# Gate and up products of two integer feed-forwards as two float32r products on a split x

## What was changed

The integer weights of gate and up stay unscaled (as float32r); the factor 1/127 moves into the silu and into the multiply, which becomes a `scalar_tensor_tensor`. For each block ScalarE writes `xhi`, a copy of x rounded to float32r, and GpSimd writes `xlo = x - xhi`; two buffers of each. Every gate and up product becomes two float32r products into the same bank. The weights of layer 4's attention move into the space of an expert's weights to make room. The diff, cut to its core:

```diff
+QSCALE = 1.0 / 127.0
-        ... ACT.Copy, scale=1.0 / 127.0).then_inc(self.copied, 1)
+        ... ACT.Copy, scale=1.0 if n % 3 < 2 else QSCALE).then_inc(self.copied, 1)
...
+                xhi, xlo = ([ph.sb(f"{n}{i}", [P, BLK], F32R) for i in range(2)] for n in ("xhi", "xlo"))
...
+                        def lower_part(b):
+                            pool.wait_ge(xhi_ready, b + 1)
+                            if b >= 2:
+                                pool.wait_ge(up_done, (b - 1) * HT)
+                            nc.gpsimd.tensor_tensor(xlo[b % 2][:, :], xcols(b), xhi[b % 2][:, :].bitcast(F32), ALU.subtract).then_inc(xlo_ready, 1)
...
                         fetch(3)
                         add_rows(2)
                         add_rows(3)
+                        lower_part(0)
                         root(2)
+                        lower_part(1)
                         root(3)
+                        lower_part(2)
+                        lower_part(3)
...
+                        lower_part(NBLK)
                         root(NBLK + 1)
                         add_bias(0)
                         scale(0)
+                        lower_part(NBLK + 1)
                         root(NBLK + 2)
...
                         def gate_up(n):
-                            pe.wait_ge(xf_ready, b + 1)
+                            pe.wait_ge(xhi_ready, b + 1)
+                            pe.wait_ge(xlo_ready, b + 1)
...
-                            nc.tensor.matmul(gate_bank[n][:, :], wguT[:, 0, bass.ts(f, P)], xcols(b), start=True, stop=True).then_inc(gate_done, 1)
+                            nc.tensor.matmul(gate_bank[n][:, :], wguT[:, 0, bass.ts(f, P)], xhi[b % 2][:, :], start=True, stop=False)
+                            nc.tensor.matmul(gate_bank[n][:, :], wguT[:, 0, bass.ts(f, P)], xlo[b % 2][:, :], start=False, stop=True).then_inc(gate_done, 1)
...
-                            nc.tensor.matmul(up_bank[n][:, :], wguT[:, 1, bass.ts(f, P)], xcols(b), start=True, stop=True).then_inc(up_done, 1)
+                            nc.tensor.matmul(up_bank[n][:, :], wguT[:, 1, bass.ts(f, P)], xhi[b % 2][:, :], start=True, stop=False)
+                            nc.tensor.matmul(up_bank[n][:, :], wguT[:, 1, bass.ts(f, P)], xlo[b % 2][:, :], start=False, stop=True).then_inc(up_done, 1)
...
+                        def upper_part(b):
+                            act.wait_ge(xf_ready, b + 1)
+                            if b >= 2:
+                                act.wait_ge(up_done, (b - 1) * HT)
+                            nc.scalar.activation(xhi[b % 2][:, :], xcols(b), ACT.Copy).then_inc(xhi_ready, 1)
...
-                            nc.scalar.activation(sg[n % 2], gate_bank[n][:, :], ACT.Silu).then_inc(silu_done, 1)
+                            nc.scalar.activation(sg[n % 2], gate_bank[n][:, :], ACT.Silu, scale=QSCALE).then_inc(silu_done, 1)
...
                                 copy_x(TURN_AT.index(c))
+                                upper_part(TURN_AT.index(c))
...
                         silus(1)
+                        upper_part(3)
                         silus(2)
                         for b in range(NBLK):
                             copy_x(NBLK + b)
+                            upper_part(NBLK + b)
...
-                            nc.vector.tensor_tensor(hid[b % 2][:, f, :], up_bank[n][:, :], sg[n % 2], ALU.mult).then_inc(hid_done, 1)
+                            nc.vector.scalar_tensor_tensor(hid[b % 2][:, f, :], up_bank[n][:, :], QSCALE, sg[n % 2], ALU.mult, ALU.mult).then_inc(hid_done, 1)
```

More of the change, by code:

```diff
@@ L7 @@
 BF16 = mybir.dt.bfloat16
+F32R = mybir.dt.float32r
 I32 = mybir.dt.int32
@@ L103, in scalar @@
         dst = wguT[:, n % 3, :] if n % 3 < 2 else wdT[:, :, :].rearrange("p f d -> p (f d)")
-        self.nc.scalar.activation(dst, self.banks[n % len(self.banks)][:, 0:HID], ACT.Copy, scale=1.0 / 127.0).then_inc(self.copied, 1)
+        self.nc.scalar.activation(dst, self.banks[n % len(self.banks)][:, 0:HID], ACT.Copy, scale=1.0 if n % 3 < 2 else QSCALE).then_inc(self.copied, 1)
 DI, DS, DC, DR = 256, 16, 4, 8
@@ L1765, in piece @@
                     return wall[:, at - n:at]
-                wqkv3 = ph.sb("wqkv3", [P, 3, P])
-                bwide = ph.sb("bwide", [P, 3 * P])
-                wo3, bow = (ph.sb(n, [P, P]) for n in ("wo3", "bow"))
+                w0 = E.w0[:, :, :].rearrange("p i f -> p (i f)")
+                wqkv3, bwide = w0[:, 0:3 * P].rearrange("p (i d) -> p i d", d=P), w0[:, 3 * P:6 * P]
+                wo3, bow = w0[:, 6 * P:7 * P], w0[:, 7 * P:8 * P]
                 flat = lambda a: a.rearrange("p k d -> p (k d)")
@@ L1791, in layer1_phases @@
                                         "normed", "row_turned", "xf_ready"))
+                xhi_ready, xlo_ready = (ph.sem(n) for n in ("xhi_ready", "xlo_ready"))
                 (q_done, k_done, v_done, q_ready, k_ready, v_ready, scored, mx_ready, lowered, ex_ready, tot_ready, rtot_ready, pr_ready,
@@ L1905, in _ @@
                         scale(1)
+                        lower_part(NBLK + 2)
                         root(NBLK + 3)
@@ L1908, in _ @@
                         scale(2)
+                        lower_part(NBLK + 3)
                         add_bias(3)
@@ L2332, in _ @@
                         copy_x(2)
+                        upper_part(2)
                         for g in range(NG):
@@ L2707, in program @@
         S.one_col = S.ones
-        S.ffn = {layer: (ph.sb(f"wguT{layer}", [P, 2, HID]), ph.sb(f"wdT{layer}", [P, HT, P])) for layer in FFN_LAYERS}
+        S.ffn = {layer: (ph.sb(f"wguT{layer}", [P, 2, HID], F32R), ph.sb(f"wdT{layer}", [P, HT, P])) for layer in FFN_LAYERS}
         S.slot = ph.sb("slot", [P, TILES], U32)
```

## The computation

```python
def _L2_ffn_ref(x, w_gate, w_up, w_down):      # _L3_ffn_ref is the same
    SCALE = 1.0 / 127.0                        # DIM = 128, HIDDEN = 384
    wg, wu, wd = (w.astype(x.dtype) * SCALE for w in (w_gate, w_up, w_down))
    gate = jnp.einsum('bsd,hd->bsh', x, wg)
    up = jnp.einsum('bsd,hd->bsh', x, wu)
    h = jax.nn.silu(gate) * up
    return jnp.einsum('bsh,dh->bsd', h, wd)
```

## Where the time went without the edit

| | |
|---|---|
| time, median of 3 (lowest to highest) | 690.63 us (690.53 to 692.45) |
| profiled execution: its own time, its span | 693.34 us, 691.6 us |
| granted TensorE clock, mean of the profiled execution | 0.959 of full |
| busy TensorE, VectorE, ScalarE, GpSimd | 86%, 65%, 57%, 53% of the span |
| gate products (L2105) | 48 records, 26.3 us, mean 631 ns |
| up products (L2116) | 48 records, 25.5 us, mean 612 ns |

### Its profile

The page is one execution under the profiler, slowest core; times in us unless marked ns, Lnnn a source line. Parts: engine busy times, 40 slices in busy tenths (PEclk is TensorE's granted clock), DMA queues, the critical chain, the costliest instruction groups (busy, mean ns, idle before and its releaser), DMA issues. The chain is left out here.

```text
span 691.6 us, 9343 instructions
## 1 busy us (share of the span) xinstructions
PE 594.5 (86%) x3108; PEld 395.4 (57%) x3108; DVE 452.7 (65%) x824; ACT 391.9 (57%) x806; POOL 369.3 (53%) x290
## 2 busy tenths in 40 slices
PE   6999887799898997787596859896999989898877
PEld 2433444355454554565455647895889767555546
DVE  6797689989899895872555588442325756354642
ACT  3689799869899673544579736221212346323350
POOL 0688598979999882776500354849205710112220
PEclk9999699999999999999799989998999999999999
DMA  4044153445567412000510011406012100000002
GB/s 120 4 112 68 25 117 76 113 113 132 123 123 139 110 30 69 0 1 8 172 29 1 8 30 28 136 31 174 20 39 72 32 1 1 0 1 0 1 0 62
DMA packets 45674, 40.14 MB, mean 58 GB/s; under 512 B 12168, under 2 KB 32570, under 8 KB 45627
## 3 DMA queue, kind: packets, MB, share of 16 engines
q1 hardware_dynamic: 44602, 37.45, 22.8%
q0 software_dynamic: 1024, 2.10, 1.0%
HBM read 33.44 MB, written 6.09 MB: 57 GB/s over the span
## 5 line engine op out<-in xcount | busy, mean ns | idle before, releaser
L408 PE MATMUL bank<-l0s_ring,all_ident 128*128 128x512 f32 x256 | 121.0, 606 | 2.6 <-POOL l0s_ring L662 2.6
L793 DVE TENSOR_TENSOR_SCAN l0s_ring<-l_XM,l0s_carry,bank 128x512 f32<-128x512 f32 x62 | 74.6, 1257 | 8.1 <-PE bank L391 7.3
L662 POOL TENSOR_TENSOR l0s_ring<-l0s_ring,l0s_c_rest 128x1024 f32<-128x1024 f32 x32 | 68.0, 2138 | 15.4 <-DVE l0s_ring L793 11.0
L408 PEld LDWEIGHTS bank<-l0s_ring,all_ident 128*128 128x128 f32 x256 | 46.4, 195 | 48.7 <-issue 41.0
L549 ACT ACTIVATE all_XNT<-l_wraw,l_wins 128x256 f32<-128x256 f32 x160 | 67.8, 495 | 9.6 <-PE bank L391 9.5
L662 POOL TENSOR_TENSOR l0s_ring<-l0s_ring,all_XF 128x1024 f32<-128x1024 f32 x31 | 64.2, 2084 | 8.0 <-DVE l0s_ring L793 7.3
L391 PEld LDWEIGHTS bank<-all_ident,all_XNT 128*128 128x128 f32 x320 | 37.7, 143 | 31.8 <-issue 17.6
L528 ACT ACTIVATE l_XM<-l_DT,l_negA 128x512 f32<-128x512 f32 x80 | 52.7, 710 | 0.0
L391 PE MATMUL bank<-all_ident,all_XNT 128*128 128x128 f32 x320 | 43.6, 278 | 7.9 <-ACT all_XNT L549 4.7
L793 DVE TENSOR_TENSOR_SCAN l0s_ring<-bank,l0s_carry,l0s_ring 128x512 f32<-128x512 f32 x34 | 41.8, 1263 | 1.8 <-POOL l0s_ring L652 1.8
L652 POOL TENSOR_TENSOR l0s_ring<-l_DTU,l0s_b_all 128x1024 f32<-128x1024 f32 x19 | 38.0, 2001 | 0.0
(11 more groups left out here) (423 smaller groups left out, 1503.0 us busy)
## 6 DMA issues: line engine op xcount, KB each, us to landing
l0s_c_rest<-bc_rows SPq DMA_DIRECT2D x16, 512.0 KB, 5.4
all_XF<-bc_rows SPq DMA_DIRECT2D x16, 512.0 KB, 5.3
l0s_b_all<-bc_rows SPq DMA_DIRECT2D x19, 256.0 KB, 6.2
l_wall<-in_L_ffn_W SPq DMA_DIRECT2D x14, 256.0 KB, 4.8
all_X<-in_L_attn_x SPq DMA_DIRECT2D x4, 256.0 KB, 3.8
gx<-l1m_TD SPq DMA_DIRECT2D x1, 1024.0 KB, 5.2
gy<-l1m_TD SPq DMA_DIRECT2D x1, 1024.0 KB, 8.6
out<-all_X SPq DMA_DIRECT2D x4, 256.0 KB, 2.3
```

Of the source, the lines that this page charges most:

```text
L408: last = nc.tensor.matmul(bank_y[j][:, :], S.ident[:, :], hc[n % CRING][:, j, :], start=False, stop=(n % DS == DS - 1))
L662: nc.gpsimd.tensor_tensor(hc[n % CRING][:, :, :], h[n % RING][:, :, :], wide(c_wide[p % HRING][:, n % 2, :]), ALU.mult).then_inc(hc_ready, 1)
L793: nc.vector.tensor_tensor_scan(h[n % RING][:, j, :], factor, added, before, ALU.mult, ALU.add).then_inc(h_ready, 1)
```

## Timing with the edit

New time over old: 1.0077, so slower.

| | before | after |
|---|---|---|
| time, median of the runs taken side by side | 692.68 us | 697.89 us |
| ratio after to before, 95% interval | | 1.0077 (1.0057 to 1.0098) |
| profiled execution: its own time, its span | 693.34, 691.6 us | 699.19, 697.5 us |
| granted TensorE clock, mean | 0.959 | 0.940 |

The change made the kernel slower by 0.77%, 5.2 us between the two medians.

The account below looks back on a forecast made before the run. It took the kernel, where changed, as a chain across engines, TensorE waiting for ScalarE between gates. About 8 us of delay plus 1.3 for the lower clock minus 9 of gains: about no change, 691.0 us, range 686.5 to 696.

Parts of the forecast that it names:

- The wait: Unit 0's gate product, behind GpSimd's last gathers and additions, can't start before about 555.6 us, 10.4 us late.
- the lower clock: Behind unit 0's wait, TensorE may come back at the lower clock, costing 1 to 1.5 us more.
- What the units beside the wait give back: Faster products return 0.9 us each in units 0 and 1, and the wait ahead of 553.31 us goes.
- 8 plus 1.3: Around units 0 and 1: about 8 us of delay stay, plus 1.3 for TensorE returning at the lower clock.
- A product of 0.43 us: A split gate or up product falls from about 0.9 to about 0.43 us, some 20 us over 48 products.
- The copies on ScalarE: ScalarE's added copies fall into its idle time.
- the sum of the later gains: 0.4 us for each further gate and the last up, in local attention and later blocks, together 9 us.
- 2.7 was forecast: Gains of about 2 us in the local attention and unit 5, and 0.7 in block 2.
- 6.2 was forecast: Gains in the blocks of layer 4: 0.5, 2.2, 1.2, 0.9 and 1.4 us.
- its 2.2 us: Gain in one block of layer 4, where the pair ran at half clock, 1.94 us.

## Afterwards

### Why the prediction failed on the size

The forecast was no change, 691.0 us in a range up to 696; the measured time is 697.89, 0.77% above the kernel before. The main cause of the loss is one place in GpSimd's order: the subtraction that makes the low part of x for the first gate and up products (unit 0) stood behind the last gathers and additions of expert rows, so that TensorE, in program order, waited 9.79 us for it. With that instruction alone moved ahead of them the kernel took 687.33 us, a ratio of 0.9929 (0.988 to 0.9978) to the kernel before instead of 1.0077.

- *The wait was foreseen, and its size held.* The prediction put unit 0's start at about 555.6 us, 10.4 late; it was 555.88. That the two agree so closely has some luck in it: this execution reached the phase 0.7 us later, and the subtraction took 1.09 us where 1.27 was counted. From the start of the recurrence's step 12 the delay was 9.9 us. The prediction also expected TensorE to come back at the lower clock, and the four float32r products of unit 0 took 1.85 us where four of them 0.23 apart, as at full clock, would take 0.92.
- *What the units beside the wait give back was over-counted.* The prediction took off 0.9 us in each of units 0 and 1, and 0.41 us for a wait ahead of unit 1's up product that was to go. Unit 0 gave nothing at half clock, and the wait in unit 1 stayed, 0.59 us: GpSimd's additions were long done, and the addition to x that the product waits for started on VectorE at 563.71 us, right behind work of the recurrence started at 563.50. The stretch around these two units lost 10.0 us, against 8 plus 1.3 forecast.
- *A product of 0.43 us* was near: 0.54 for gate and 0.46 for up. The copies on ScalarE fell into idle time, as forecast, but for one: the silu of unit 2 started right behind a copy, and TensorE waited 0.32 us for it (570.78 us) where it had not waited in the kernel before.
- *The step that failed is the sum of the later gains*, 9 us. They came to 4.9, and this is 4.1 of the 4.8 us by which the whole sum was wrong. From the local attention to layer 4's first projection, 2.7 was forecast and 2.8 came. In the blocks among layer 4's head attention 6.2 was forecast (0.5, 2.2, 1.2 and 0.9 + 1.4) and 2.1 came: 0.33, 1.17, a loss of 0.44, and 1.05.

What stood in the place of those gains is first the clock. In three blocks TensorE waits 3.36, 3.27 and 2.82 us for ScalarE's table load and silu (2.56, 2.48 and 2.02 before), and behind each of these waits records at half clock came; in the profiled execution of the kernel before they came behind the first alone. With idle TensorE filled there by ten unused 128x128 products in each, on top of the moved subtraction, the clock stayed at 1.00 and the three blocks shortened by 2.5 us in the trace. The prediction priced the lower clock only behind the long wait. It also booked as a gain, in its 2.2 us, a pair that ran at half clock in the one execution it read; with seven such products in each of the three waits of the kernel before, that block took 16.30 us instead of 17.84, without any split.

That the longer waits make the clock fall is not shown. With all of the change made except that each product was again one float32 product, the waits were 2.56, 2.48 and 2.02 us, as in the kernel before, and half clock came behind all three. Against that execution the split products win 7.9 us behind the stretch with the long wait, not far from the 9 forecast; against the kernel before, whose one profiled execution kept the full clock in two of the three blocks, they win 4.9.

Second, VectorE's normalise limits what the full clock can give. GpSimd's new subtraction, 1.09 us, pushes its root and its bias addition back, and the bias addition then runs beside the normalise, which takes 2.06 us instead of 1.10. In the profiled execution of the kernel after, at half clock, TensorE didn't wait for it. With the clock held at full by the fillers it ended last, and TensorE waited 0.57 us for it in each of two blocks. Filled like this, the blocks among layer 4's head attention gave 4.6 us of the 6.2 forecast, and these waits are 1.1 of what was still missing. The Trainium skill's page "SBUF — State Buffer", section "Who interferes with whom", says that VectorE and GpSimd share one pair of ports, that VectorE's `tensor_scalar` can take this pair in a two-port mode, and that the engine that issues first then keeps it for its whole instruction while the other is blocked. The rows agree: GpSimd began at 643.99 us for 1.27, VectorE at 644.05, and of the four instructions of the normalise only the first was long, 1.29 us where the others took 0.33; it ended 0.08 us after GpSimd's addition.

What stays open is how often the clock falls. The same float32 pair behind the same wait of 2.48 us ran at full clock in the kernel before and at half clock in the kernel with the split made and not used, so a single profile does not give the mean loss; and the timed gain of the fillers on top of the moved subtraction, 1.9 us, is within the intervals. The last half microsecond of the missing 6.2 stays open too.

### What to carry to other kernels

When a change gives an engine a new input to wait for, find where its maker stands in that engine's program order, at the first use above all: one 1.09 us instruction in the wrong place cost 10 us here, twice the 4.9 us that the kernel won elsewhere. Where products stand behind waits for another engine, count the gain of shorter ones at the lower clock as well as the full one, and don't book as a gain a slow pair that one execution happened to meet. A small instruction added to an engine off the path moves its later ones, and may put them beside work that they slow.

### What the runs showed of the hardware

- A float32r product of 128x128 weights by 512 columns starts 0.23 us after the one before it at full clock and 0.43 at half; a float32 product takes 0.86 to 0.94 at full clock, in two records. The Trainium skill's page "FP8 and Floating Point Precision", section "TensorE Precision Notes", has true float32 as four passes through the array. If a float32r product is one pass the trace agrees, as 0.86 is 3.7 times 0.23.
- Behind a wait of one and the same length the clock fell in some executions and not in others: behind 2.46 us ahead of unit 5 it stayed up in the kernels before and after, and fell in both kernels with the moved subtraction (0.63 us records at 587.05 and 590.12 us); behind 1.85 us in unit 1 it fell in one of those two and stayed up in the other.
- VectorE's normalise (four `tensor_scalar` instructions) went from 1.10 to between 2.06 and 2.08 us when GpSimd's addition had begun beside it 0.06 to 0.07 us earlier, both times in each of three kernels: the one after and the two with the moved subtraction.
